# SiLU by ScalarE's own function instead of tanh and VectorE products, and one block of exponentials per head, in a gated delta-rule layer with experts

## The diff under test

ScalarE applies its function Silu where it took the tanh: in place on the tiles of q, k and v after the convolution, from PSUM to gz for z, and from PSUM for an expert's gate. The VectorE products that followed are gone (the multiplication by the up-projection stays), and so are the buffer and the semaphores between the two steps and the constants for the factor of two. The two halves of a head's exponentials now stand together, behind the last tap of that stretch and ahead of the first SiLU and of the second half of `out_by_channel`; ahead of the first head's body, the exponentials of head 1 stand ahead of its first taps.

```diff
@@ ScalarE
-            def half_tanh(h, j):
+            def silu(h, j):
                 drained_from_a(a, h, QKJ if j < 4 else VJ, j % 4)
-                a.wait_ge(s["act_done"], h * 8 + (j - 1 if j > 1 else 0) + 1)
-                a.activation(th[:, j % 2], y_of(h, j), ACT.Tanh, scale=0.5).then_inc(s["tanh_done"], 1)
+                a.activation(y_of(h, j), y_of(h, j), ACT.Silu).then_inc(s["act_done"], 1)
-            def z_tanh(h, g, more):
+            def z_silu(h, g):
                 filled_a(a, h, ZJ, g)
...
-                a.activation(th[:, g % 2], ring_a[g][:], ACT.Tanh, scale=0.5).then_inc(s["z_tanh"], 1)
+                a.activation(gz[:, 4 * g:4 * g + 4].rearrange("p m d -> p (m d)"), ring_a[g][:], ACT.Silu
+                             ).then_inc(drained_a[g], 1)
@@ ScalarE, body
                 out_squares(n, 3)
                 if most:
+                    tap(n + 2, 3)
                     decays(n + 2, 0)
-                    tap(n + 2, 3)
-                    half_tanh(n + 2, 0)
+                    decays(n + 2, 1)
+                    silu(n + 2, 0)
                 out_by_channel(n, 1)
                 if most:
-                    half_tanh(n + 2, 1)
-                    decays(n + 2, 1)
+                    silu(n + 2, 1)
                 if more:
                     v_by_token(n + 1)
                 if most:
-                    half_tanh(n + 2, 2)
-                    half_tanh(n + 2, 3)
+                    silu(n + 2, 2)
+                    silu(n + 2, 3)
@@ ScalarE, ahead of the first body
             decays(0, 0)
             decays(0, 1)
+            decays(1, 0)
+            decays(1, 1)
             for j in (0, 2):
                 tap(1, j)
                 tap(1, j + 1)
-                half_tanh(1, j)
-                half_tanh(1, j + 1)
+                silu(1, j)
+                silu(1, j + 1)
             v_by_token(0)
-            decays(1, 0)
-            decays(1, 1)
@@ VectorE
-            def silu(h, j):
-                d.wait_ge(s["tanh_done"], h * 8 + j + 1)
-                d.scalar_tensor_tensor(y_of(h, j), th[:, j % 2], 1.0, y_of(h, j), ALU.add, ALU.mult
-                                       ).then_inc(s["act_done"], 1)
-            def z_gate(h, g):
-                d.wait_ge(s["z_tanh"], h * 4 + g + 1)
-                d.scalar_tensor_tensor(gz[:, 4 * g:4 * g + 4].rearrange("p m d -> p (m d)"), th[:, g % 2], 1.0,
-                                       ring_a[g][:], ALU.add, ALU.mult).then_inc(drained_a[g], 1)
@@ VectorE, body
                     conv(n + 1, 7)
-                    silu(n + 1, 4)
-                    silu(n + 1, 5)
                     square_sums(n + 1)
...
                     a_of(n + 1, 1 - parity)
-                    silu(n + 1, 6)
-                    silu(n + 1, 7)
...
                 recur(n, 0, ())
-                z_gate(n, 0)
-                recur(n, 1, (lambda: z_gate(n, 1), invert[0]))
-                z_gate(n, 2)
-                recur(n, 2, (lambda: z_gate(n, 3), invert[1]))
+                recur(n, 1, invert[0:1])
+                recur(n, 2, invert[1:2])
...
                     conv(n + 2, 3)
-                    silu(n + 2, 0)
-                    silu(n + 2, 1)
                 accumulate(n, 1)
-                if most:
-                    silu(n + 2, 2)
-                    silu(n + 2, 3)
@@ experts
-                    a.activation(thf[:, b], bank[2 * b][:], ACT.Tanh, scale=0.5).then_inc(s["f_tanh"], 1)
+                    a.activation(thf[:, b], bank[2 * b][:], ACT.Silu).then_inc(s["f_tanh"], 1)
...
-                    d.scalar_tensor_tensor(h_, thf[:, b], 1.0, bank[2 * b][:], ALU.add, ALU.mult
-                                           ).then_inc(s["f_gated"], 1)
-                    d.wait_ge(s["f_gated"], e * 2 + b + 1)
-                    d.tensor_tensor(h_, h_, bank[2 * b + 1][:], ALU.mult).then_inc(s["f_h"], 1)
+                    d.tensor_tensor(h_, thf[:, b], bank[2 * b + 1][:], ALU.mult).then_inc(s["f_h"], 1)
```

More of the change, by code:

```diff
@@ L72 @@
 MASKED = -1e30
-EP_NORMS, EP_XN2, EP_EXP, EP_COMB = (2, 6, 36), 7, 13, 34
+EP_NORMS, EP_XN2, EP_EXP, EP_COMB = (2, 6, 35), 7, 13, 33
 def recurrence_jobs():
@@ L159, in build @@
         yv = sb("yv", [P, 4, 512])
-        th = sb("th", [P, 2, 512])
         sq = sb("sq", [P, 2, 512])
@@ L225, in build @@
             "filled_a", "filled_b", "pro_filled", "pro_dve", "pro_act", "pro_pool", "gates_ready",
-            "tap_done", "tanh_done", "act_done", "sq_done", "ss_done", "k_sq_done", "k_inv_done", "src_done", "sums_read", "v_ready",
-            "z_tanh", "masked", "exp_done", "dec_scaled", "nmat_done", "n_ready", "base_done",
+            "tap_done", "conv_done", "act_done", "sq_done", "ss_done", "k_sq_done", "k_inv_done", "src_done", "sums_read", "v_ready",
+            "masked", "exp_done", "dec_scaled", "nmat_done", "n_ready", "base_done",
             "w_done", "vd_done", "x_gated", "sq2_done", "ss2_done", "rr2_done", "x_scaled",
@@ L230, in build @@
             "ep_dve", "ep_act", "ep_pool", "ep_pe", "router_loaded", "ep_drained", "out_stored",
-            "f_w_loaded0", "f_w_loaded1", "f_w_loaded2", "f_w_loaded3", "f_gu", "f_tanh", "f_gated", "f_h", "f_down", "f_y", "comb_ready", "acc_cleared", "layer_done")}
+            "f_w_loaded0", "f_w_loaded1", "f_w_loaded2", "f_w_loaded3", "f_gu", "f_tanh", "f_h", "f_down", "f_y", "comb_ready", "acc_cleared", "layer_done")}
         drained_a = [sem(f"drained_a{i}") for i in range(4)]
@@ L477, in head_factors @@
                 po.wait_ge(s["ss_done"], h * 4 + 5)
-                po.tensor_scalar(q_eps[:, h % 2], ss[:, UNITS:M], 4.0 * D * D * RMS_EPS, 16.0 * D * D * RMS_EPS * L2_EPS,
+                po.tensor_scalar(q_eps[:, h % 2], ss[:, UNITS:M], D * D * RMS_EPS, D * D * RMS_EPS * L2_EPS,
                                  ALU.mult, ALU.add).then_inc(s["sums_read"], 1)
@@ L844, in _ @@
         def _(a):
+            a.sem_inc(s["act_done"])
             pa = Steps(a, s["pro_act"])
@@ L902, in v_by_token @@
                     a.activation(v[:].rearrange("p (u r) d -> p u r d", r=R)[:, b * CH:(b + 1) * CH, r, :],
-                                 ring_a[i][:].rearrange("p (u d) -> p u d", d=D), ACT.Copy, scale=0.5
+                                 ring_a[i][:].rearrange("p (u d) -> p u d", d=D), ACT.Copy
                                  ).then_inc(drained_a[i], 1)
@@ L971, in body @@
                 if more:
-                    half_tanh(n + 1, 4)
+                    silu(n + 1, 4)
                     tap(n + 1, 6)
-                    half_tanh(n + 1, 5)
+                    silu(n + 1, 5)
                     tap(n + 1, 7)
@@ L981, in body @@
                 if more:
-                    half_tanh(n + 1, 6)
-                    half_tanh(n + 1, 7)
+                    silu(n + 1, 6)
+                    silu(n + 1, 7)
                 merge(n, 6)
@@ L986, in body @@
                 recur(n, 0)
-                z_tanh(n, 0, more)
-                z_tanh(n, 1, more)
+                z_silu(n, 0)
+                z_silu(n, 1)
                 recur(n, 1)
-                z_tanh(n, 2, more)
-                z_tanh(n, 3, more)
+                z_silu(n, 2)
+                z_silu(n, 3)
                 recur(n, 2)
@@ L1021, in _ @@
                 tap(0, j)
-                half_tanh(0, j - 1)
-            half_tanh(0, 7)
+                silu(0, j - 1)
+            silu(0, 7)
             squares(0)
@@ L1047, in _ @@
                     a.wait_ge(s["f_gu"], e * 2 + b + 1)
-                    a.activation(thf[:, b], bank[2 * b][:], ACT.Tanh, scale=0.5).then_inc(s["f_tanh"], 1)
+                    a.activation(thf[:, b], bank[2 * b][:], ACT.Silu).then_inc(s["f_tanh"], 1)
         @blk.vector
         def _(d):
-            for name in ("act_done", "ss_done", "ss2_done"):
+            for name in ("ss_done", "ss2_done"):
                 d.sem_inc(s[name])
@@ L1152, in square_sums @@
                         d.wait_ge(s["ss_done"], h * 4 + 3)
-                        d.tensor_scalar(k_sq[:], ss[:, 0:UNITS], 4 * L2_EPS, None, ALU.add).then_inc(s["k_sq_done"], 1)
+                        d.tensor_scalar(k_sq[:], ss[:, 0:UNITS], L2_EPS, None, ALU.add).then_inc(s["k_sq_done"], 1)
                         d.wait_ge(s["k_sq_done"], h + 1)
@@ L1317, in body @@
                     conv(n + 2, 3)
-                    silu(n + 2, 0)
-                    silu(n + 2, 1)
                 accumulate(n, 1)
-                if most:
-                    silu(n + 2, 2)
-                    silu(n + 2, 3)
             for j in range(8):
                 conv(0, j)
-                if j:
-                    silu(0, j - 1)
-            silu(0, 7)
             square_sums(0)
@@ L1334, in _ @@
             conv(1, 1)
-            silu(1, 0)
-            silu(1, 1)
             invert_blocks(0)
@@ L1339, in _ @@
             conv(1, 3)
-            silu(1, 2)
-            silu(1, 3)
             for n in range(NK - 2):
@@ L1413, in _ @@
```

(2 more changed lines are left out.)

## The program it belongs to

```python
# attention: B, S, H = 2, 512, 256; 16 key heads, 32 value heads of 128, chunks of 128 in the kernel
x = hidden + layernorm(attn(layernorm(hidden)))
def attn(x):
    q, k, v, z = split(x @ W_qkvz); b, a = split(x @ W_ba)
    q, k, v = silu(causal_conv4(concat(q, k, v)))        # silu(x) = x * sigmoid(x)
    beta, g = sigmoid(b), -exp(A_log) * softplus(a + dt_bias)
    core = chunk_gated_delta_rule(l2norm(q) / sqrt(128), l2norm(k), v, g, beta)   # decays exp(g_i - g_j), a triangular solve,
                                                         # and a state carried from chunk to chunk
    x = core * silu(z)
    return (x * rsqrt(mean(x * x) + eps) * norm_weight) @ W_out
# feed-forward: 8 experts (top 2) and a shared part; x + layernorm(ffn(layernorm(x)))
h = silu(x @ w_gate) * (x @ w_up);  y = h @ w_down;  routed = sum(combine * y)
```

## Baseline

| what | value |
|---|---|
| time, median of 3 runs | 1614.77 us (1614.76 to 1615.67) |
| profiled execution: own time / span | 1613.16 us / 1611.2 us |
| TensorE matmuls busy | 1383.8 us, 86% |
| VectorE busy | 1245.8 us, 77% |
| ScalarE busy | 718.2 us, 45% |
| GpSimd busy | 622.0 us, 39% |
| chain that ended last | VectorE 46%, TensorE 42%, ScalarE 5%, nothing shown 3%, GpSimd 3% |
| products of q and k (L1135, yqk) / of v (L1135, yv) / of z (L1141), VectorE | 86.0 / 74.0 / 43.4 us |
| one head in the steady part, 703.0 to 788.3 us: TensorE / VectorE / ScalarE / GpSimd busy | 77.55 / 71.53 / 43.68 / 37.96 us of 85.3 |
| mean granted TensorE clock in 706 to 709 / 709 to 713 / 713 to 718 us | 0.77 / 0.75 / 1.00 |

### Profiler output for the unedited kernel

How to read it: one execution, slowest core, us unless ns; L and a number is a source line. 1 busy time by engine, 2 the same in 40 slices (tenths; PEclk the granted TensorE clock), 3 DMA queues, 4 the chain that set the end, 5 groups by cost and what they waited for, 6 DMA issues and landing times.

```text
span 1611.2 us, 23573 instructions
## 1 busy us (share of the span) xinstructions
PE 1383.8 (86%) x8184; PEld 1091.9 (68%) x8184; DVE 1245.8 (77%) x2519; ACT 718.2 (45%) x1598; POOL 622.0 (39%) x472
## 2 busy tenths in 40 slices
PE   3649898989999998989898989899998999884995
PEld 2328686867777776868686768687777768773553
DVE  4677888788897979797979787888879797555656
ACT  1424554546363545464545555463646364340110
POOL 2154435263535353544544452626352534321000
PEclk8779999999999999999999999999999999996998
DMA  1122101111111111111111011111111110110010
GB/s 35 46 53 55 18 23 47 24 47 27 40 34 40 33 40 34 40 34 40 34 39 23 20 43 24 46 27 40 34 40 34 40 27 8 27 50 16 26 33 26
DMA packets 173266, 55.11 MB, mean 34 GB/s; under 512 B 108288, under 2 KB 173056, under 8 KB 173152
## 3 DMA queue, kind: packets, MB, share of 16 engines
q1 hardware_dynamic: 173152, 53.62, 13.9%
HBM read 46.11 MB, written 7.47 MB: 33 GB/s over the span
## 4 chain that ended last, share of the span: by engine, by line
DVE 46%; PE 42%; ACT 5%; issue 3%; POOL 3%; DMA 0%; POOLq 0%; DVEq 0%; ACTq 0%
DVE yv L1125 8%; DVE prod L1189 7%; PE bank L653 5%; PE bank L748 5%; PE bank L819 4%; DVE yqk L1135 4%; DVE yv L1135 4%; PE bank L618 4%; DVE yqk L1125 4%; PE bank L687 4%; PE bank L673 3%; DVE attn L1172 3%; DVE ublk L1192 2%; PE bank L704 2%; DVE ss_out L1269 2%
## 5 line engine op out<-in xcount | busy, mean ns | idle before, releaser
L1125 DVE SCALAR_TENSOR_TENSOR yqk<-bank,convT,yqk 128x511 f32<-128x511 f32 (+2 forms) x192 | 140.7, 746 | 15.0 <-ACT yqk L867 10.5
L1125 DVE SCALAR_TENSOR_TENSOR yv<-bank,convT,yv 128x511 f32<-128x511 f32 (+2 forms) x192 | 140.7, 746 | 11.3 <-ACT yv L867 6.8
L748 PE MATMUL bank<-Wo,T 128*128 128x256 f32 x512 | 140.4, 435 | 7.1 <-ACT T L963 6.1
L519 POOL TENSOR_TENSOR Xm<-Xm,gz 128x512 f32<-128x512 f32 x64 | 86.0, 1353 | 151.1 <-DVE Xm L1244 146.1
L1189 DVE TENSOR_TENSOR prod<-ublk,nblk 128x4 f32<-128x4 f32 (+6 forms) x224 | 133.3, 595 | 6.2
L642 PE MATMUL bank<-xnT,Wqk 128*128 128x512 f32 x256 | 124.5, 614 | 13.2 <-DMA Wqk<-L_attn_W_qkvz_dram 7.6
L748 PEld LDWEIGHTS bank<-Wo,T 128*128 128x128 f32 x512 | 110.6, 222 | 33.1 <-issue 9.7
L509 POOL TENSOR_TENSOR n<-nmat,merge 128x512 f32<-128x512 f32 x64 | 85.9, 1379 | 118.8 <-DVE nmat L1172 118.8
L653 PE MATMUL bank<-Wz,xnT 128*128 128x256 f32 x512 | 121.9, 381 | 0.0
L642 PE MATMUL bank<-xnT,Wv 128*128 128x512 f32 x256 | 118.8, 598 | 0.3 <-DVE yqk L1125 0.2
L486 POOL TENSOR_TENSOR v<-v,k_norm 128x2048 f32<-128x2048 f32 x16 | 57.6, 3603 | 148.2 <-ACT v L902 148.2
(11 more groups left out here) (177 smaller groups left out, 3266.7 us busy)
## 6 DMA issues: line engine op xcount, KB each, us to landing
dec<-decay_rows SPq DMA_DIRECT2D x32, 512.0 KB, 5.5
Wqk<-L_attn_W_qkvz_dram SPq DMA_DIRECT2D x16, 256.0 KB, 2.9
Wv<-L_attn_W_qkvz_dram SPq DMA_DIRECT2D x16, 256.0 KB, 6.1
UT<-inv_blocks SPq DMA_DIRECT2D x256, 16.0 KB, 2.0
Wz<-L_attn_W_qkvz_dram SPq DMA_DIRECT2D x16, 256.0 KB, 3.4
Wo<-L_attn_W_out_dram SPq DMA_DIRECT2D x16, 256.0 KB, 3.7
attn<-_attn_hidden_states_dram SPq DMA_DIRECT2D x2, 1024.0 KB, 5.5
raw_blocks<-nmat SPq DMA_DIRECT2D x128, 16.0 KB, 1.7
```

Source lines behind the costliest of these rows:

```text
L519: po.tensor_tensor(core[:, ms], core[:, ms], gz[:, ms], ALU.mult).then_inc(s["x_gated"], 1)
L748: mm = pe.matmul(ring_b[OUTJ[k] % 4][:, i * 256:(i + 1) * 256], xT[:, 4 * g + 2 * i + r], Wo[:, r], start=(r == 0), stop=(r == R - 1))
L1125: t = d.scalar_tensor_tensor(y_of(h, j)[:, back:], ring_a[j % 4][:, 0:S - back], tap_of(TAPS - 1 - back, h, j), y_of(h, j)[:, back:], ALU. ...
```

## Timing with the edit

Slower: a run takes 1.7% more time than it did.

| | before | changed |
|---|---|---|
| time, median | 1614.76 us (1613.31 to 1615.67, 4 runs) | 1641.57 us (1637.71 to 1644.73, 4 runs) |
| ratio, 95% interval | | 1.0166 (1.0139 to 1.0192) |
| span of the profiled execution | 1611.2 us | 1643.0 us |
| TensorE / VectorE / ScalarE busy | 1383.8 / 1245.8 / 718.2 us | 1393.0 / 1046.0 / 757.4 us |
| one steady head, gram to gram | 85.33 us | 86.48 and 87.6 us in turn |

The kernel became 1.7% slower although VectorE lost 200 us of work. A "head" here is the distance between the starts of the `gram` matmuls of two heads (L673 before, L672 after), read from TensorE's timeline.

What follows compares the result with a forecast made beforehand. TensorE was taken to bound the repeated head; 14 heads +36 to +50, prologue +11, last two heads -6 and feed-forward -1 gave +40 to +54 us; predicted 1658 us, range 1625 to 1685.

Steps and rivals of the forecast that it cites:

- later copy: Steady head, second output half: ScalarE's copy comes after tap, exponentials, two loads and SiLU, so TensorE's L748 starts 5.3 us later.
- VectorE's return: Steady head: fewer VectorE products end TensorE waits worth 2.7 us, 2.2 for vn and about 0.5 of small waits.
- the last two heads: End of the repeated heads: no exponentials stand in these two bodies, so they return 6 us together.
- the prologue: Ahead of the first body: exponentials wait for GpSimd's mask, inversion starts some 16 us later, vanished products return 5; +11 us.
- The clock: Steady head, after TensorE's gap at the copy: the gap grows and the granted clock falls, about 1 us more per head.
- the feed-forward part: The feed-forward part of the kernel: the change returns 1 us there.
- Exp and Silu displace each other's table: ScalarE, assumption: Exp and Silu need different tables, one load of 1.28 us each per head.
- The strongest rival: Exp and Silu share a table and TensorE's clock stays up: a head gains 1.5 us, about 1598 us; faster had 0.13.

## Afterwards

### Why the prediction was right

The forecast was 1658 us (1625 to 1685) with slower as the likeliest; 1641.57 us was measured, 26.8 above the kernel before where 43 were forecast. The path was right: ScalarE's later copy in front of a TensorE that waits for it. In a steady head the later copy was put 0.6 us too high and VectorE's return about 1.1 us too low, which both made the forecast too slow. The return of the last two heads was put too high, which took back part of that, and in the prologue one term had about the right size for a wrong reason.

**The main cause**, first: ScalarE's copy of the turned output (`out_by_channel`, second half), on which TensorE's product with W_out waits, stands in the changed kernel behind the last tap, 16 exponentials of 128 x 128 in one block, two table loads of 1.28 us and a SiLU. In 14 heads TensorE waits 4.5 to 5.0 us there at one stroke, where its wait for this copy was 0.4 us at most before. With the exponentials put back into two halves in the bodies (and the last tap behind the first half), SiLU kept and four loads in a head, the kernel took 1568.3 us instead of 1641.6: that order costs 73 us, more than the whole loss. What TensorE lost there was in part paid by the VectorE products that are gone, and so the net was 26.8 us.

**The account by runs.** Taking the VectorE products out with nothing put in (Tanh for SiLU, both orders as before) gave 1552.4 us against 1615.3 before: -62.9. The same with the orders of the change gave 1600.0: +47.6 for the orders. SiLU in place of Tanh in these orders, that is the table loads, gave 1641.6: +41.5. The three sum to +26.2 (+26.8 measured beside its own runs of before, 1614.8). The loads have no price of their own: in the order of the change two loads a head cost 40.9 us over the 14 heads of the profiled executions (1219.1 against 1178.2), in the order of before four loads a head cost 3.2 us (1144.8 against 1141.6). SiLU with both orders as before was not run; by these runs it would take about 1558 us (1568.3 less the 10.4 of the prologue), an estimate.

**The later copy, forecast +5.3 us a head.** TensorE's product with W_out (L748, L747 after) starts 6.64 us behind the start of the last projection before and 11.36 after: +4.7. The copy itself is 5.1 us later, near the forecast; but before, TensorE could not use the first copy at once, since it was still turning the second tile until 708.05. That is the 0.4 us that the sum left out.

**The clock, forecast about +1 us a head.** From the start of the product with W_out to the next v projection took 714.83 - 708.11 = 6.72 us before and 6.98 and 8.09 in two neighbouring heads after: +0.8 in the mean. The granted clock stood at 0.50, the 1.2 GHz level, from 707.6 to 711.0 us before, and from 723.4 to 733.6 us after, where TensorE had waited 2.9 us up to 723.6 and waited again from 725.7 to 730.2. Right in kind and nearly in size.

**What VectorE gives back, forecast 2.7 us a head.** This was the term of a head that was most off. With the products out and the orders of before, steady heads were 81.8 us instead of 85.33: 3.5 us. The wait for vn, 2.2 us, went as forecast; so did those for Xm (0.4), st (0.4) and w_ (0.2), 1.0 together where the sum had 0.5, while one of 0.2 for acc came. The rest is in TensorE's busy time, 77.58 us a head before and 76.97 there. In the changed kernel the measured head of 87.05 us (mean), 1.7 above the one before, leaves 4.7 + 0.8 - 1.7 = 3.8 us for this term, by subtraction. So the net of the 14 heads is +23.1 us in the profiled execution (from `gram` of head 1 to that of head 15), where the sum had +36 to +50.

**The prologue, forecast +11 us.** The exponentials of head 1 wait for the mask (101.4, forecast 101.2), the tap follows at 106.1 instead of 89.5, and the inversion of head 0 starts at 111.4 instead of 96.25, +15.1, where 16 was said. The `gram` of head 1 starts at 156.68 instead of 145.59: +11.1. So 4.0 us came back on the way, where the forecast had 5 for the products that vanish from the convolutions. They are not where it came from: with the products out and nothing else changed this `gram` started only 1.9 us earlier than before (143.72). In the kernel before one small product of the inversion, 128 x 16, started at 97.05 beside GpSimd's mask and took 4.23 us, until that mask had ended at 101.24; with the inversion at 111.4 the mask is past, the same product takes 0.18 us, and the inversion lasts 8.7 us instead of 12.75 (the rows stand in the last section). That the sum of +11 fits to 0.1 us is luck. Putting that order back alone took 10.4 us off. The tap came 1.3 us earlier than forecast because no load stood ahead of these exponentials: head 0's had left their set in place.

**The last two heads and the feed-forward part, forecast -7 us.** The `gram` of head 15 starts 1375.79 - 1341.61 = 34.2 us later, and the profiled execution ends 31.8 us later: -2.4, about the one vn wait of 2.2 us that lies behind this `gram`, at 1353. This is a step that failed: the sum let both of the last heads return what a steady head returns, 6 us together, but beside the recurrence of the last head VectorE had only the four products of z, and TensorE's wait for vn there was 0.5 us before and after. The feed-forward part, in which TensorE is never kept waiting by the products, gave 0.2 us. So in the profile +11.1, +23.1 and -2.4 make 31.8 us, against 40 to 54 by the forecast's terms. (The profiled execution was the longest of its four, 1644.73 us.)

**Exp and Silu displace each other's table** was taken as an assumption: the profile of the kernel before had only shown that Tanh needs no load beside Exp. The after profile has 16 loads ahead of SiLUs and 15 ahead of exponentials, 1283 ns each. The strongest rival, with 1598 us, said that they share one and that TensorE's clock stays up. Its first half falls with these rows, its second with the mean granted clock, 0.952 before and 0.922 after. With Tanh in place of SiLU, and so without the loads, but with the orders of the change, the kernel took 1600.0 us at 0.929: the rival's price was about right for that case, though not its clock. The Trainium skill, "ScalarE activation tables: per-element evaluation and per-set limits", section "What a function is on this engine", says that two functions of different sets are one load of 1283 ns apart; the trace agrees to the nanosecond. The Trainium skill, "ScalarE: Activation LUTs", section "What ACT_TABLE_LOAD costs", adds a drain of about 1380 ns to each switch. The trace doesn't show it: the tap ends at 721.43, the load starts at 721.44, the exponentials at 722.74. By that figure a head would have paid 2.8 us more, an estimate from the page, than the rows show.

The Trainium skill, "ScalarE: Activation LUTs", section "Table sets: the hidden batching unit", advises to do all calls of one set together. That is what the change did with the exponentials, and here it was the slower way by 73 us: the block stood ahead of a copy that TensorE waits for.

### What to carry to other kernels

A function that needs another activation table is priced by where its loads and its neighbours stand in ScalarE's order, not by their number: here four loads a head, where ScalarE had time, cost less than two ahead of a copy that the bounding engine waits for. When calls are grouped to save table loads, write down what stands behind the group, and let small copies that feed TensorE go first. Work taken off an engine that is not the bound still pays where its order makes TensorE wait; price it from TensorE's waits, count the small ones, and look for them anew in the heads at the end.

### What was not expected of the hardware

The heads of the changed kernel take 86.48 and 87.6 us in turn, with the same instructions, and with TensorE's product with W_out (L747) starting as far behind the last projection (11.36 and 11.37 us). Windows of two neighbouring heads (columns: busy time of TensorE, weight loads, VectorE, ScalarE, GpSimd, each with its count, then the granted clock, DMA share and GB/s):

```profile
679.47:765.95 86.48, 77.78 (x486) 63.69 (x484) 59.72 (x128) 46.02 (x101) 37.00 (x27) 0.94 0.15 34
725.00:730.00 5.00, 0.71 (x4) 0.31 (x2) 4.86 (x8) 4.97 (x13) 0.00 (x0) 0.50 0.37 34
730.00:735.00 5.00, 4.82 (x15) 4.02 (x16) 1.15 (x2) 1.14 (x3) 0.00 (x0) 0.64 0.19 57
723.39:733.63 10.24, 5.53 (x16) 4.27 (x17) 6.89 (x10) 7.72 (x20) 1.09 (x2) 0.50 0.33 50
811.50:816.50 5.00, 0.22 (x2) 0.00 (x0) 4.86 (x8) 4.97 (x13) 0.00 (x0) 0.56 0.36 34
816.50:821.50 5.00, 4.83 (x12) 3.88 (x13) 1.11 (x2) 1.12 (x3) 0.00 (x0) 0.50 0.20 57
812.14:822.38 10.24, 5.71 (x14) 4.58 (x15) 5.33 (x8) 5.45 (x12) 0.00 (x0) 0.50 0.25 42
765.95:853.56 87.61, 78.08 (x487) 63.87 (x485) 59.71 (x128) 46.03 (x101) 36.98 (x27) 0.94 0.14 34
...
```

In the first head the clock is back at the 2.4 GHz level for part of the stretch behind the gap (0.64 in 730 to 735); in the second it stays at the 1.2 GHz level through 816.5 to 821.5 (0.50), and L747 takes 6.51 us for 16 matmuls instead of 5.39. The stretch at the lower level is as long in both, but it begins at 723.4 in the first, 6.8 us ahead of L747, and at 812.1 in the second, 4.5 us ahead, so that more of it falls on L747. From the start of L747 to the next v projection the first head takes 0.3 us more than the kernel before, the second 1.4. The kernel with the same orders and no loads shows three lengths in turn, 83.4, 84.35 and 84.85 us. What sets the turn was not tried.

A VectorE product of two SBUF tiles is held up beside GpSimd. In the kernel before, the product at 716.33 took 3.86 us and ended 0.55 us after GpSimd had scaled v (716.04 to 719.64); the next one, at 720.12, took 0.68 us, as did the one of 713.62 beside an idle GpSimd. The small product at 97.05, beside the mask from 96.75 to 101.24, took 4.23 us and ended 0.04 us after the mask. In the changed kernel it starts at 112.22, where GpSimd is idle, and takes 0.18 us (last row):

```profile
713.62 0.69 DVE L1135 SCALAR_TENSOR_TENSOR yqk<-th,yqk 128x512 f32<-128x512 f32 x1
...
716.33 3.86 DVE L1135 SCALAR_TENSOR_TENSOR yqk<-th,yqk 128x512 f32<-128x512 f32 x1 [0.84 <-ACT th L874]
...
716.04 3.60 POOL L486 TENSOR_TENSOR v<-v,k_norm 128x2048 f32<-128x2048 f32 x1 [8.92 <-ACT v L902]
...
97.05 4.23 DVE L1189 TENSOR_TENSOR prod<-ublk,nblk 128x16 f32<-128x16 f32 x1
...
112.22 0.18 DVE L1173 TENSOR_TENSOR prod<-ublk,nblk 128x16 f32<-128x16 f32 x1
...
```

This agrees with the Trainium skill, "GPSIMD Engine Reference", section "1. Specifications", which has GpSimd's way to SBUF shared with VectorE, with contention for VectorE instructions of two SBUF inputs. It goes with the whole trace of the kernel before: 14 of the 64 products of q and k took 3.86 us and nearly all the others 0.68 (mean 1378 ns); the 30 products of v that ran wholly beside GpSimd took 1.77 us in the mean, the 34 beside an idle GpSimd 0.68; and the 29 products of z wholly beside GpSimd, which read one operand from PSUM, took 0.68. The chain through the 4.5 us of the products at 716.33 and 720.12 was real in the kernel before, but TensorE was busy for 19.93 of the 20 us from 716, so there was little for their removal to give there. No run separated what the hold-up cost from what the products cost.
